# Graph network kernel: low one-hots tile by tile, 38-column sums, degrees inverted earlier, PE's node steps a chunk later

### What does this kernel compute?

```python
n = _ln(_mlp(node_feat, ...)); e = _ln(_mlp(edge_feat, ...))            # D = H = 64
for s in range(2):
    ce = jnp.concatenate([e, n[senders], n[receivers]], axis=-1)
    e = e + _ln(_mlp(ce, edge_blk_w0[s], ...))
    agg = jax.ops.segment_sum(e, receivers, num_segments=num_nodes)
    n = n + _ln(_mlp(jnp.concatenate([n, agg], axis=-1), node_blk_w0[s], ...))
x = _layernorm(x + _mlp(n, dec_w0, dec_b0, dec_w1, dec_b1))
# _sage_conv: mean over the edges of x[src], by dst, then two small products
h = relu(_sage_conv(x, edge_index, W1_l, b1, W1_r)); out = _sage_conv(h, edge_index, W2_l, b2, W2_r)
x = _layernorm(x + out)
```

### What was edited?

The low one-hot of a chunk was one tensor_tensor of 128x1024 with two broadcast float32 operands; it is now eight tensor_scalar operations of 128x128 that compare the float16 row of numbers with one scalar per partition. The copy of the keys (now_key) is gone, and the pair one-hots take their scalars from the key table itself. The one-hots of the sums, and so the sum products and their places in ps_seg, are 38 columns wide instead of 64. The inversion of the degrees, 32 columns in each chunk of the second phase, is done 64 columns at a time from the 8th chunk after a block is ready in the first phase (the last block's in the second phase). PE's node steps come one chunk later, and in the middle of its turn instead of at its end.

```diff
 RUN = 256
 PROWS = PARTS * D_NODE
 SROWS = D + PROWS
-WCOLS = 64
+WCOLS = WIN
 SWEEP = 256
 NT = -(-N_NODES // P)
 NPAD = SWEEP * -(-NT * P // SWEEP)
...
 SETS = 3
 GROUPS = [range(0, NCH % SPAN)] + [range(c, c + SPAN) for c in range(NCH % SPAN, NCH, SPAN)]
 HOME = len(GROUPS) - 1
-RDEG = 32
+RDEG = 64
 
 assert sum(TILES_OF) == NT and HALF == TILES * D and HI0 * WIN <= 512 and WROWS <= P
-assert SPAN * WIN <= 512 and NT * D_NODE <= 512 and RDEG * (NCH - 1) >= NT * P
+assert SPAN * WIN <= 512 and NT * D_NODE <= 512
 
 
 
...
                 j = c - READY[b] - 2
                 if 0 <= j < STEPS[p]:
                     yield b, j
+
+        def to_invert(p, c):
+
+            for b in range(NB):
+                i = c - (READY[b] + 8 if b < NB - 1 else 8)
+                if p == (b == NB - 1) and 0 <= i < TILES_OF[b] * P // RDEG:
+                    yield b, FIRST_TILE[b] * P + i * RDEG
 
         END = NCH + 1
         LAST = [READY[-1] + 2 + n for n in STEPS]
...
 
                 def body(c, k, u):
                     first, enc, nxt, now, old = (chunk(c, k, u, d) for d in (3, 2, 1, 0, -1))
+                    steps = [] if g else list(at_step(p, c - 1))
                     if p == 0:
                         if enc:
                             second(0, s["enc_h"], s["enc_z"], s["enc_y"], enc[0])
...
                             back(0, s["enc_z"], s["enc_e"], s["enc_zt"], nxt[0], z_enc[nxt[2]])
                         if old:
                             back(1, s["blk_z"], s["blk_e1"], s["blk_zt"], old[0], z_blk[old[2]])
+                        for b, j in steps:
+                            node_step(0, 0, b, j)
                         if first:
                             enc_pre(*first)
                         if old:
...
                             seg(*summing)
                         if p == 1 and nxt:
                             second(1, s["blk_h"], s["blk_z"], s["blk_y"], nxt[0])
+                        for b, j in steps:
+                            node_step(1, 0, b, j)
                         if p == 1 and now and not g:
                             for half in range(2):
                                 count_pairs(half, *now)
-                    if not g:
-                        for b, j in at_step(p, c):
-                            node_step(p, 0, b, j)
 
                 if g:
                     rounds(pe, *((1, 3), (1, 1), (0, 0), (0, 0))[p], body)
...
                         for j in range(STEPS[p]):
                             node_step(p, 1, b, j)
                 else:
-                    every((3, 1)[p], body, LAST[p])
+                    every((3, 1)[p], body, LAST[p] + 1)
 
             def weigh(p):
 
...
                 s, q = PH[1], u % 2
 
                 def lo_rows():
-                    v.tensor_copy(now_key[q][:, :], key_em[:, c * TILES:(c + 1) * TILES]).then_inc(s["now"], 1)
                     wait(dve, s["paired"], 2 * c - 2)
-                    v.tensor_tensor(lo_oh[q], bc(iota[:, 0:P].unsqueeze(1), [P, TILES, P]),
-                                    bc(lo_em[:, c * TILES:(c + 1) * TILES].unsqueeze(2), [P, TILES, P]),
-                                    ALU.is_equal).then_inc(s["lo"], 1)
+                    for t in range(TILES):
+                        last = v.tensor_scalar(lo_oh[q][:, t, :], pair_iota[:, 0:P],
+                                               lo_em[:, c * TILES + t:c * TILES + t + 1], None, ALU.is_equal)
+                    last.then_inc(s["lo"], 1)
 
                 def tile(t):
                     g, i = divmod(t, GROUP)
                     if i == 0:
                         wait(dve, s["paired"], 2 * c - 1 + g)
-                        dve.wait_ge(s["now"], c + 1)
-                    ins = v.tensor_scalar(pair_oh[g][:, i, :], pair_iota, now_key[q][:, t:t + 1], None, ALU.is_equal)
+                    ins = v.tensor_scalar(pair_oh[g][:, i, :], pair_iota,
+                                          key_em[:, c * TILES + t:c * TILES + t + 1], None, ALU.is_equal)
                     if i == GROUP - 1:
                         ins.then_inc(s["pair_oh"], 1)
 
...
                         v.tensor_tensor(tgt, tgt, src, ALU.add).then_inc(s["added"], 1)
                         dve.wait_ge(s["added"], c * NSW + w + 1)
 
-                def invert(c):
-                    cols = rdeg[:, c * RDEG:(c + 1) * RDEG]
+                def invert(b, lo):
+                    cols = rdeg[:, lo:lo + RDEG]
+                    dve.wait_ge(nb["deg"], b + 1)
                     v.tensor_scalar(cols, cols, 1.0, None, ALU.max).then_inc(nb["inverted"], 1)
-                    dve.wait_ge(nb["inverted"], c + 1)
+                    dve.wait_ge(nb["inverted"], lo // RDEG + 1)
                     v.reciprocal(cols, cols)
 
                 def normal(lo, hi, fill, at):
...
                         add_up(old[0])
                     for b, j in steps:
                         node_step(0, b, j)
+                    if not g:
+                        for b, lo in to_invert(0, c):
+                            invert(b, lo)
 
                 def body_b(c, k, u):
                     new, nxt, now, old = (chunk(c, k, u, d) for d in (2, 1, 0, -1))
...
                             sums_one_hot(*nxt)
                     for b, j in steps:
                         normal_step(1, b, j)
-                    if now and not g and c < NCH - 1:
-                        invert(c)
+                    if not g:
+                        for b, lo in to_invert(1, c):
+                            invert(b, lo)
                     for b, j in steps:
                         node_step(1, b, j)
 
```

More of the change, by code:

```diff
@@ L184, in build @@
         prw_ring = [sb(f"prw_ring{u}", [WROWS, 2, D], bf16) for u in range(DEPTH)]
-        now_key = [sb(f"now_key{q}", [P, TILES]) for q in range(2)]
         set_words = SPAN * PAIRS // 2
@@ L285, in build @@
                               if not n.startswith(("attr", "enc", "e1_out", "blk_zt", "blk_e1")))
-        counting = " e1_in0 e1_in1 src_in keyed now lo pair_oh paired halved out0 out1"
+        counting = " e1_in0 e1_in1 src_in keyed lo pair_oh paired halved out0 out1"
         PH = [sems(f"p{p}", (names, block_only + counting, sums, sums)[p]) for p in range(4)]
```

### Where does the old version spend its time?

How to read it: one execution, slowest core, us unless ns; L and a number is a source line. 1 busy time by engine, 2 the same in 40 slices (tenths; PEclk the granted TensorE clock), 3 DMA queues, 4 the chain that set the end, 5 groups by cost and what they waited for, 6 DMA issues and landing times. The chain is left out here.

```text
span 2534.5 us, 46227 instructions
## 1 busy us (share of the span) xinstructions
PE 2093.7 (83%) x14169; PEld 1297.0 (51%) x14169; DVE 1694.6 (67%) x5470; ACT 636.4 (25%) x1117; POOL 1667.3 (66%) x1624
## 2 busy tenths in 40 slices
PE   8798999898999998984877788887787787786576
PEld 5465566565665665652444444444444444443436
DVE  5576577576575675665778778678787687677212
ACT  2233233333332333321222222122222122121111
POOL 1777777777777777735777777767767777763000
PEclk9999999999899999996988898888899899888756
DMA  2333333233232333312333333333333333221804
GB/s 59 89 85 81 79 87 86 77 90 80 77 87 76 90 83 81 85 54 77 94 94 94 85 92 98 86 90 93 86 95 94 87 96 97 70 69 29 339 25 169
DMA packets 217679, 228.59 MB, mean 90 GB/s; under 512 B 127597, under 2 KB 138990, under 8 KB 216002
## 3 DMA queue, kind: packets, MB, share of 16 engines
q1 hardware_dynamic: 162226, 170.94, 20.3%
q0 software_dynamic: 51584, 52.93, 11.4%
q10 hardware_dynamic: 3616, 1.69, 0.3%
HBM read 172.98 MB, written 52.41 MB: 89 GB/s over the span
## 5 line engine op out<-in xcount | busy, mean ns | idle before, releaser
L598 POOL DMA_INDIRECT arena<-send_tab,idx_ring x812 | 833.0, 1026 | 377.8 <-issue 265.5
L598 POOL DMA_INDIRECT more_slots<-send_tab,idx_ring x800 | 821.3, 1027 | 262.8 <-issue 258.5
L1546 DVE TENSOR_REDUCE var_buf<-arena 128x8 f32<-128x520 f32 x303 | 209.6, 693 | 361.1 <-ACT arena L785 360.8
L780 ACT ACTIVATE arena<-ps_pre,packed 128x512 f32<-128x512 f32 x303 | 208.3, 687 | 889.3 <-PE ps_pre L1058 622.3
L1521 DVE TENSOR_SCALAR arena<-arena,now_key 128x950 bf16<-128x950 f16 x808 | 384.1, 482 | 5.7 <-PE ps_zt L997 2.7
L1079 PEld LDWEIGHTS ps_seg<-arena 128*64 128x64 f32 x4848 | 291.4, 146 | 186.4 <-issue 180.6
L1016 PE MATMUL ps_y<-w_bd,arena 128*128 128x128 f32 x2424 | 377.8, 303 | 0.0
L1016 PEld LDWEIGHTS ps_y<-w_bd,arena 128*128 128x128 f32 x2424 | 317.2, 204 | 75.6 <-issue 75.6
L1079 PE MATMUL ps_seg<-arena 128*64 128x64 f32 x4848 | 334.2, 236 | 0.2 <-DVE agg L1575 0.2
L785 ACT ACTIVATE arena<-ps_y 128x512 f32<-128x512 f32 x303 | 181.0, 597 | 497.0 <-PE ps_y L1016 495.2
L1058 PE MATMUL ps_pre<-arena,packed 128*128 128x512 f32 x404 | 266.2, 745 | 3.0 <-ACT arena L791 3.0
(11 more groups left out here) (210 smaller groups left out, 2312.7 us busy)
## 6 DMA issues: line engine op xcount, KB each, us to landing
arena<-rel_dram SPq DMA_DIRECT2D x202, 228.0 KB
arena<-pairs_dram SPq DMA_DIRECT2D x9, 3087.5 KB, 15.1
e_dram<-arena SPq DMA_DIRECT2D x101, 256.0 KB
arena<-e_dram SPq DMA_DIRECT2D x101, 256.0 KB
pairs_dram<-arena SPq DMA_DIRECT2D x88, 237.5 KB
arena<-send_tab,idx_ring POOLq DMA_INDIRECT x812
more_slots<-send_tab,idx_ring POOLq DMA_INDIRECT x800
prw_ring<-recv_parts SPq DMA_DIRECT2D x404, 14.2 KB
```

The lines of the kernel that those rows point to most:

```text
L598: nc.gpsimd.indirect_dma_start(out=g_deep[c % SLOTS][:, t, :], out_offset=None, in_=tab, in_offset=bass.IndirectOffsetOnAxis(ap=idx_ring[u ...
L780: nc.scalar.activation(h_buf[i], ps_pre[i][:, :], ACT.Silu, bias=bias).then_inc(h, 1)
L1546: v.tensor_reduce(out=var_buf[:, i * TILES:(i + 1) * TILES], in_=sq_buf[i][:, :, :], axis=AX.X, op=ALU.add).then_inc(done, 1)
```

### How fast was the old version?

| | before |
|---|---|
| median of 3 runs | 2539.1 us (2537.76 to 2541.25) |
| the profiled execution | 2536.66 us |
| its span | 2534.5 us |
| PE busy | 2093.7 us (83%) |
| DVE busy | 1694.6 us (67%) |
| POOL busy | 1667.3 us (66%), x1624 |
| ACT busy | 636.4 us (25%) |

### What was predicted before the run?

POOL was taken to bound the second phase, so only shorter gathers could help: 0.5 us x 101 chunks = 50 us there, plus some 5 us over both phases, gave 2484 us, range 2450 to 2524 us.

### What happened to the run time?

The kernel now needs 5.4% less time.

The kernel after takes 2400.6 us (median of 4 runs, 2396.2 to 2414.2) against 2540.2 us (4 runs) before it: ratio 0.9458, 95% interval 0.9416 to 0.95. That is 140 us or 5.4% less, two and a half times the 55 us I had forecast, and outside my range. The profiled execution, 2412.2 us long, is the longest of the four. I read from it how the time is shared out, not the total.

The account below looks back on a forecast made before the run.

Parts of the forecast that it names:

- They lie on an engine with slack against POOL, so I count nothing for them: PE's stalls at the node steps, such as 53.8 us at L961: taken away by later steps, counted as no gain.
- I called POOL saturated: Second phase: POOL's 699 gathers busy 750.9 of 1000 us, nearly all the other 249.8 us issue, not waits for another engine.
- In the drain at each phase's end the steps are a plain chain and stay: End of both phases: PE's node steps remain a plain chain there, with no gain counted.
- The held gathers: Second phase, gathers beside the low one-hot: up to 0.66 us a chunk too long, 0.1 to 0.15 left; 50 us off.
- For the two-operand one-hot of the sums and the inversions: Narrower sums one-hot, and inversions taken out of the second phase: some 5 us off over both phases.
- The narrower sum products also shorten PE only: PE's sum products: narrower ones shorten only PE, which has slack against POOL; no size given.
- The case that I made against a gain: Eight small operations stretch POOL like the one, inversions cost some 10 us in first phase: 2549 us; slower by over 0.2%: 0.06.
- as I had reckoned (1.4 us): DVE's eight small low one-hots: about 0.17 us each at most, 1.4 against 1.22 us plus the copy.

### Why was the prediction too small?

**The main cause of the 140 us is two holds on the same pipeline, and I had counted only one.** DVE's one-hots with two operands in SBUF made POOL's gathers longer; and PE stood at its node steps, waiting for what DVE makes at the end of the same chunk's turn, and by that made POOL late too. PE's node steps one chunk later took 62 us off alone, the low one-hots with one operand took 34 us off alone, both together took 118 us off; the sums' one-hots at 38 columns brought 17 us more on top of them, and the earlier inversions some 6 us, which can't be told from nothing.

**The step that failed: nothing was counted for PE's stalls at the node steps ("They lie on an engine with slack against POOL, so I count nothing for them").** Moving those steps by a chunk was worth 62 us alone. I called POOL saturated because nearly all its idle time was put down to "issue". But 0.30 us before each gather was its usual gap, 210 of the 249.8 us in the 1000 us that I read of the second phase; the other 40 us lay nearly all in 17 gaps of over 0.5 us, which are waits that the profile didn't name. With the node steps alone one chunk later, one such gap was left. The timeline of before shows one of the gaps (start us, duration us, engine, line; SPq is SyncE issuing a DMA):

```profile
1500.66 1.06 POOL L598 DMA_INDIRECT more_slots<-send_tab,idx_ring  x1 [0.30 <-issue]
...
1500.99 1.02 ACT L771 ACTIVATE arena<-ps_zt 128x494 bf16<-128x494 f32 x2 [2.64 <-PE ps_zt L997]
...
1502.04 0.35 SPq L491 DMA_DIRECT2D pairs_dram<-arena  x1
...
1502.45 0.42 SPq L423 DMA_DIRECT2D idx_ring<-in_src_em  x1
...
1504.98 0.94 POOL L598 DMA_INDIRECT more_slots<-send_tab,idx_ring  x1 [3.26 <-issue]
```

The indices of a coming chunk are loaded by SyncE, and in its program that load stands behind the store of the pair counts of an earlier chunk. The store waits for ACT's copy, and the copy for PE's pair products (2.64 us of idle before it). So a late PE made POOL late, by way of the index load and not of the ring of gathered rows. This path is read from the program and the traces: before six of the 17 gaps' gathers the load was issued 2.50 to 2.65 us earlier. No run moved the load, and in the last five gaps, in chunks whose counts are not stored, what held it was not traced. Why PE was late stands a chunk earlier:

```profile
1489.61 0.22 DVE L1458 TENSOR_TENSOR x_em<-xc,rstd_buf 128x64 f32<-128x64 f32 x1
...
1489.88 1.02 PE L984 MATMUL ps_node<-ident,x_em 128*16 128x128 f32 x4 [6.73 <-DVE x_em L1458]
...
1492.25 2.08 PE L1058 MATMUL ps_pre<-arena,packed 128*128 128x512 f32 x2
...
1494.26 1.97 PE L1079 MATMUL ps_seg<-arena 128*64 128x64 f32 x16
```

At the end of its turn PE asked for what DVE makes at the end of the same turn, and stood for 6.73 us. Then its products ran at half their rate: L1058 took 2.08 us against 1.13 us in an undisturbed chunk. The windows of before say why (stretch, its length, busy us of PE, PEld, DVE, ACT and POOL, granted TensorE clock, DMA share, GB/s):

```profile
1482.70:1489.88 7.18, 0.45 (x3) 0.00 (x1) 6.90 (x27) 1.02 (x2) 5.66 (x6) 0.73 0.23 62
1489.88:1496.40 6.52, 6.52 (x29) 3.75 (x29) 2.07 (x6) 0.69 (x1) 5.30 (x5) 0.51 0.22 48
1496.40:1501.00 4.60, 4.60 (x28) 2.85 (x28) 2.89 (x11) 0.60 (x2) 3.38 (x5) 1.00 0.41 98
```

After PE had been busy for 0.45 of 7.18 us, the granted clock was 0.51 for the next 6.5 us, the lower of its two levels (1.2 GHz), and then 1.00. The Trainium skill ("TensorE: Matmul & The Clock Gate", the section "HAM oscillation — how this bites in real kernels") warns of just this, a clock that drops behind gaps of PE; the trace agrees, with 0.51 behind a gap of 6.73 us. So the stall cost PE twice, and PE's slack against POOL, on the average of the phase, was not there in the chunks with a node step. How much of the 62 us is the wait and how much the clock, no run shows. With the steps one chunk later alone, PE's waits for DVE at this place (L984) fell from 43.1 us in 7 to 5.5 us in 2.

**"In the drain at each phase's end the steps are a plain chain and stay", so nothing was to be gained there, was wrong too.** The last block's chain stays (two of the waits for DVE, of 3.8 us at most, are still there), but what stands ahead of it got shorter: POOL stood 51.0 us before the first gather of the second phase, and with the node steps alone moved it was 40.3 us. The two phase ends gave 21 us with that part alone, and 20 us in the whole change.

**The held gathers: the mechanism was right, the size too small.** I had expected POOL's gathers to get shorter once the low one-hot had one operand, and so they did. I took 50 us off the second phase for it, from one gather that was 0.66 us too long and 0.1 to 0.15 us that would be left. Over all gathers it was 0.70 us a chunk (70.8 / 101) before and 0.12 us (11.9 / 101) after; with the low one-hot alone changed the held time of the second phase (what its 806 gathers took over 0.94 us each) fell by 61 us, and the waiting (what POOL's idle time before them was over 0.30 us each) rose by 30 us. For the two-operand one-hot of the sums and the inversions I had some 5 us over both phases; they brought 17 and some 6 us. With the width alone changed the held time fell by 32 us, 18 of them in the first phase, where the gathers beside the sums' one-hots (0.68 us, two operands) had been 27 us too long in sum. That a gather's time is the kernel's time held only after PE had been freed: with the low one-hots alone the 61 us turned into 34 us, with the width alone 32 us into nothing.

**"The narrower sum products also shorten PE only"** named a gain that is next to nothing: at the full clock a row of 16 products took 1.12 us with 38 columns and 1.15 us with 64.

**The case that I made against a gain did not come:** eight small operations that stretch POOL as much as the one did, and 10 us lost to the inversions in the first phase. The eight cost DVE 1.43 us a chunk, as I had reckoned (1.4 us), but barely hold POOL; and the first phase took 1017.1 us from first to last gather with the inversions in it and 1020.8 us without them.

A rule that fits the holds: the Trainium skill ("SBUF — State Buffer", the section "Who interferes with whom") says that a VectorE instruction with two SBUF inputs contends with a GpSimd instruction that reads SBUF, because its second input comes through an interface that the two share. The traces agree: a gather beside the old low one-hot, two inputs in SBUF, took 1.60 us instead of 0.94. The same section infers, for a probe in which a tensor_tensor did not stall a DMA, that such an operation leaves the generation of a DMA's descriptors alone. The indirect gathers here were delayed: they were 43 us longer in sum when eight small one-operand comparisons of float16 were made two-operand ones of float32 and nothing else was changed. The measurement decides.

What stays open: the ten runs with the width alone, which showed no gain, had a lower granted clock (0.864 to 0.878 against 0.891 to 0.898), and the profiled one 23 us more waiting of POOL. That PE's stalls turned its gain into waiting is argued from these sums, not shown by a run of its own; that the same width is worth 17 us, and 18 us of held time, with the stalls gone supports it. Open too is whether the second operand or its float32 holds the gathers: no run changed one without the other.

### What carries over to other kernels?

Subtract an engine's usual gap from its idle time before calling it saturated: what is left over, in a few long gaps marked "issue", can be a wait through an in-order queue on the engine that you took for the idle one. A step that asks in its own turn for what another engine makes at the end of the same turn belongs one turn later. And where GpSimd issues gathers without a pause, write VectorE's SBUF comparisons with one tensor operand (float16 here) and a scalar, even if they take VectorE longer; they are not free, as the pair one-hots of that form still hold 32 us of gathers.

### What did the runs show of the hardware that I had not expected?

- A gather's indirect DMA on POOL takes 0.94 us and is followed by 0.30 us; beside a 1.22 us tensor_tensor with two float32 SBUF operands it took 1.60 us, beside eight one-operand float16 comparisons of 1.43 us in all 0.95 to 1.13 us, and beside one-operand float16 comparisons of 128x950 it is 0.11 us longer in the mean.
- One wait of PE of 6.7 us was followed by 6.5 us at a granted clock of 0.51, in which a pair of 512-column products took 2.08 us instead of 1.13 us.
- At the full clock 16 sum products took 1.12 us with 38 columns and 1.15 us with 64; their weight loads are 128x64 in both.
